# Moving the steps that prepare a batch's edge weights from tiles 12-29 to tiles 18-31

## The edit

The steps of the chain stand behind later tiles: the first (`pick`) behind tile 18 instead of 12, the last (`copy_fades`) behind tile 31 instead of 29. The whole chain spans 13 tiles instead of 17. ScalarE's copy of the own rows (`place`) goes from tile 11 to 17, and its eight row DMAs of an even batch stand behind tiles 19 to 26, one each, instead of behind every second tile from 13 to 27. The instructions are the same.

```diff
--- before.py
+++ after.py
@@ -1083,10 +1083,10 @@
                         V.tensor_scalar(fade_t[:], c.is_tile[:], carry_sum[:], inverse[:, 0:1], ALU.mult,
                                         ALU.mult).then_inc(prep_by_dve, 1)
 
-                    return {0: [same_], 1: [cut_], 13: [add, leak], 14: [forth, back], 15: [last], 17: [carries, bring],
-                            18: [own, full], 19: [shift], 21: [sum_forth], 22: [sum_back, ends_],
-                            24: [pass_sums, carry_sums, bring_sums], 26: [own_sum, sum_full, guard],
-                            27: [invert, weigh, fade]}
+                    return {0: [same_], 1: [cut_], 19: [add, leak], 20: [forth, back, last], 22: [carries, bring],
+                            23: [own, full, shift], 25: [sum_forth], 26: [sum_back, ends_],
+                            27: [pass_sums, carry_sums, bring_sums], 29: [own_sum, sum_full, guard],
+                            30: [invert, weigh, fade]}
 
                 def make_window(k, q, p, by):
                     dve.wait_ge(mm_done, 2 * k + 2)
@@ -1226,9 +1226,9 @@
                         act.wait_ge(prep_by_pe, by_pe(b, "fades"))
                         A(fades[q][:].rearrange("p a t -> p (a t)"), p_fade,
                           ACT.Copy).then_inc(prep_by_act, 1)
-                    steps = {12: pick, 19: probs, 29: copy_fades}
+                    steps = {18: pick, 24: probs, 31: copy_fades}
                     if q == 1:
-                        steps[11] = place
+                        steps[17] = place
                     return steps
 
                 def own_numbers(k, o):
@@ -1241,7 +1241,7 @@
                     act.dma_start(own_rows[OWN_BY_SP + r:OWN_BY_SP + r + 1, :],
                                   d[f"table{layer}"][bass.ds(node, 1), :]).then_inc(own_in, 16)
 
-                OWN_AT = ([s for s in range(13, 29, 2)], [s for s in range(TPB) if s % 4 != 3])
+                OWN_AT = ([s for s in range(19, 27)], [s for s in range(TPB) if s % 4 != 3])
 
                 def batch(k, q, ahead):
                     b = 2 * k + q
@@ -1361,7 +1361,7 @@
                         for a in range(2):
                             m = M(p_fade[:, a * TPB:(a + 1) * TPB], c.to_rows[:, a, :], fade_t[:], start=True, stop=True)
                         m.then_inc(prep_by_pe, 1)
-                    return {13: eT, 15: last, 17: bring, 22: ends_, 24: bring_sum, 27: turn, 28: fades_}
+                    return {19: eT, 20: last, 22: bring, 26: ends_, 28: bring_sum, 30: turn, 31: fades_}
 
                 def batch(b, q, ahead):
                     steps = prep(b + 1, 1 - q) if ahead else {}
```

## The program it belongs to

```python
el = jnp.einsum('nhd,hd->nh', feat, attn_l)
er = jnp.einsum('nhd,hd->nh', feat, attn_r)
e = jax.nn.leaky_relu(el[src] + er[dst], NEG_SLOPE)
m = jax.ops.segment_max(e, dst, num_segments=N)
ex = jnp.exp(e - m[dst])
den = jax.ops.segment_sum(ex, dst, num_segments=N)
a = ex / jnp.maximum(den[dst], 1e-09)
out = jax.ops.segment_sum(a[:, :, None] * feat[src], dst, num_segments=N)
```

## Where the time went without the edit

| | |
|---|---|
| time, median of 3 runs | 3032.67 us (3028.91 to 3034.83) |
| the profiled execution's own time | 3030.83 us |
| its span | 3029.0 us |
| granted TensorE clock, mean | 0.816 |
| busy: PE, DVE, ACT, POOL | 72%, 72%, 34%, 61% |
| first and last gather in the edge stages | 473.8 us, 2629.6 us |

### One profiled run, no edit

One profiled execution on the slowest core, in us unless ns is written; L12 is line 12 of the kernel. 1 busy time (PEld: TensorE's weight loads), 2 busy tenths in 40 slices (PEclk: granted clock), 3 DMA queues, 4 the chain that ended last, 5 costly groups with the idle time before them and its releaser, 6 DMA issues. The chain is left out here.

```text
span 3029.0 us, 70009 instructions
## 1 busy us (share of the span) xinstructions
PE 2180.6 (72%) x10990; PEld 1788.1 (59%) x10990; DVE 2175.2 (72%) x8175; ACT 1043.6 (34%) x2748; POOL 1850.0 (61%) x1956
## 2 busy tenths in 40 slices
PE   7999991566666666666693566666666666679999
PEld 4666661455666565565672455555665655656668
DVE  6777774677777777777763677777877777777742
ACT  3555550233333333333340233333333333344420
POOL 2222226777777777777657777777777777514433
PEclk9999996777777777777795777777777777789999
DMA  4111114444444444444325444444444444312214
GB/s 146 46 46 44 43 43 130 115 114 115 114 115 114 115 115 114 114 115 114 94 81 155 115 114 114 115 114 115 114 114 114 115 115 115 85 56 64 65 32 141
DMA packets 173162, 304.43 MB, mean 101 GB/s; under 512 B 47361, under 2 KB 116509, under 8 KB 172302
## 3 DMA queue, kind: packets, MB, share of 16 engines
q0 software_dynamic: 83616, 225.28, 28.0%
q1 hardware_dynamic: 85374, 74.33, 8.1%
q10 hardware_dynamic: 3824, 1.74, 0.2%
HBM read 268.09 MB, written 33.08 MB: 99 GB/s over the span
## 5 line engine op out<-in xcount | busy, mean ns | idle before, releaser
L900 POOL DMA_INDIRECT rows<-table,idx_now x1638 | 1556.5, 950 | 499.3 <-issue 466.1
L1376 PE MATMUL p_part<-window,scaled 128*128 128x128 f32 x6656 | 1231.9, 350 | 223.3 <-DVE scaled L1097 161.3
L1376 PEld LDWEIGHTS p_part<-window,scaled 128*128 128x128 f32 x6656 | 1105.9, 253 | 313.3 <-ACT acc L1258 200.6
L1258 ACT ACTIVATE acc<-p_part 128x254 f32 x1664 | 638.4, 384 | 1254.9 <-PE p_part L1376 1010.5
L1097 DVE TENSOR_TENSOR scaled<-rows,p_w 128x512 f32<-128x512 f32 x832 | 565.9, 680 | 55.1 <-ACT fades L1227 54.9
L1107 DVE SCALAR_TENSOR_TENSOR acc<-acc,fades,p_part 128x1 f32 x3328 | 559.5, 209 | 50.8 <-ACT acc L1258 34.5
L1093 DVE TENSOR_TENSOR window<-p_w,rel 128x256 f32<-128x256 f32 x832 | 349.5, 420 | 126.5 <-PE p_part L1376 68.7
L464 POOL DMA_INDIRECT er_start<-fe,start_i x49 | 48.9, 999 | 308.0 <-DVE fe L549 308.0
L1327 PE MATMUL p_e<-ident,el 128*128 128x128 f32 x52 | 20.0, 385 | 239.1 <-ACT el L1217 239.1
L638 PE MATMUL p_z<-w1a,xnT 128*128 128x512 f32 x392 | 186.7, 599 | 0.5 <-ACT xnT L584 0.5
L655 PE MATMUL p_fe<-fused,yT 128*128 128x264 f32 x784 | 182.6, 386 | 2.6 <-ACT yT L599 2.6
(11 more groups left out here) (299 smaller groups left out, 2576.4 us busy)
## 6 DMA issues: line engine op xcount, KB each, us to landing
own_rows<-table SPq DMA_DIRECT2D x2496, 1.0 KB
rows<-table,idx_now POOLq DMA_INDIRECT x1638
own_rows<-table ACTq DMA_DIRECT2D x832, 1.0 KB
table<-fe SPq DMA_DIRECT2D x49, 132.0 KB, 1.8
table<-fe_next SPq DMA_DIRECT2D x49, 132.0 KB, 1.9
x_rows<-xm SPq DMA_DIRECT2D x49, 128.0 KB, 1.7
x<-x_rows SPq DMA_DIRECT2D x49, 128.0 KB, 2.2
x<-in_x SPq DMA_DIRECT2D x48, 128.0 KB, 2.1
```

What stands on the lines that cost most here:

```text
L900: nc.gpsimd.indirect_dma_start(out=rows[q][:, s, :], out_offset=None, in_=d[f"table{layer}"], in_offset=bass.IndirectOffsetOnAxis(ap=idx_n ...
L1258: A(c.acc[:, :, bass.ds(at[s % 8] + 1, P - 1)], p_part[s % RING][:, 0:2 * P].rearrange("p (a n) -> p a n", a=2)[:, :, 1:P], ACT.Copy).then ...
L1376: m = M(p_part[s % RING][:, a * P:(a + 1) * P], scaled[:, at, s % 2, a * P:(a + 1) * P], window[:, at, s % 2, :], start=True, stop=True)
```

## On the chip

The kernel needs nearly the same time, 0.18% more.

The kernel became slightly slower: 3035.48 us (median of 14 runs, 3029.58 to 3040.39) against 3029.30 us for the kernel before, measured beside it (14 runs, 3026.39 to 3034.83). The ratio is 1.0018, with a 95% interval of 1.001 to 1.0026. The prediction was 3026 us, faster.

What follows compares the result with a forecast made beforehand. The prediction took GpSimd's gathers to pace both edge stages, unchanged; from 3032.7 us it took 8.6 us for fewer tiles after the last gathers and added 2.2 us for longer fades waits: 3026.3, rounded to 3026 us, range 3019 to 3055.

Steps and rivals of the forecast that it cites:

- GpSimd's pace stays as it was: In both edge stages: the change adds and removes no gather, so GpSimd still sets the pace, 1.25 us a gather.
- Six plain tiles less behind the last gather: After each edge stage's last gather VectorE has six tiles less to do: 4.3 us a stage, 8.6 us in two.
- The wait for the fades grows: At the chain's end VectorE waits 2.1 us instead of 1.0 us a batch; about 2 us lost in the two tails.
- the 3.2 us a pair: ScalarE's copy of el waits 3.2 us per pair of batches for gathered rows; this slack absorbs 2.2 us, leaving 1.0 us.
- The way to slower: Squeezed steps make VectorE or TensorE wait at more places, 1 us a batch: about 3078 us, 3044 us at a third.
- "Slower": Outcome for the whole kernel: the change makes it slower; chance 0.35.
- "within 0.2%": Outcome for the whole kernel: its time stays within 0.2%; chance 0.24.

## Afterwards

### Why the prediction was wrong

The main cause first. In the chain of steps that prepares a batch's weights VectorE waits for ScalarE twice: in the middle for the exponentials, and at the end for the fades, the factors without which it can't scale the next batch's first tiles. After the change it waits 1.9 us a batch more in these two places: 1.1 us more for the fades (54.9 us in 52 batches before, 111.8 us after) and 0.84 us for the exponentials (43.6 us, where there was no such wait). In the first edge stage that made VectorE's path through two batches slightly longer than GpSimd's 63 gathers, which had set the pace. VectorE fell behind the gathers: the start of the chain (ScalarE's copy of `el`) came 2.8 us after the start of a batch's last gather in the fifth batch and 11.4 us after it in the 25th. The head start at the end of the stage, six tiles less to do behind the last gather, for which the steps had been moved, was used up. In the second stage the two paths were nearly equal (2.8 us grew to 4.6 us), and part of the head start was left.

Four runs show it. With ScalarE's exponentials one tile earlier (behind tile 23 for 24) the kernel took 3028.3 us instead of 3035.5 us, and with only the end of the chain one tile earlier 3028.1 us. With one reciprocal of 0.95 us more on VectorE in each batch, 49 us in all, the kernel after rose by 40.6 us, and the kernel before by about 3 us.

Point by point:

- **GpSimd's pace stays as it was.** Right. The gathers of the first stage took 1026.9 us from first to last start before and 1026.2 us after, those of the second 1026.4 and 1026.7 us. The Trainium skill, "Perfetto Trace Analysis", section "What 'DMA-bound' means", says that an issuing engine whose track is solid with DMA slices is bound by descriptor generation and not by data movement. The trace agrees in so far as gathers filled GpSimd's track for 0.95 us of every 1.25 us, while the DMA engines had a busy share of 0.43; what GpSimd does in the 0.95 us no run here shows.
- **Six plain tiles less behind the last gather, 4.3 us a stage, less the longer wait for the fades: 6.4 us in all.** Right in mechanism, and seen as soon as VectorE kept up. With the exponentials behind tile 23, the time from the last gather to VectorE's last `fix` was 82.1 us in the first stage and 48.6 us in the second, before 85.3 and 51.8 us: 3.2 us less in each, 6.4 us in all. The timed runs show less of it, 2.1 us at a ratio of 0.9993 (0.9984 to 1.0002). In the profile of that kernel the gathers of the two stages took 0.5 and 1.4 us longer than before, which takes part of it back; the rest stays open. In the kernel after the time behind the last gather was 89.0 us in the first stage, 3.7 us more than before, and 50.0 us in the second, 1.8 us less.
- **The wait for the fades grows from 1.0 to 2.1 us a batch.** Right: 2.15 us.
- **"In the other batches it is paid from the 3.2 us a pair: 2.2 us of it go, and 1.0 us is left."** This is the step that failed, by a mis-sized term. The wait for the exponentials was missing in it, 0.84 us a batch or 1.7 us a pair, so 3.9 us of new waits stood against a slack taken as 3.2 us. The slack itself was read well: over 11 pairs in each stage it was 3.3 us a pair in the first and 4.0 us in the second. The dictionaries in the diff show where the term comes from: VectorE's `down` stood behind tile 19 and ScalarE's `probs` behind 19 too, and after the change they stood behind 23 and 24. As ScalarE does `probs` behind its copy of tile 24, it waits for that tile's products, which came 1.1 us after it was free.
- **The way to slower: 1 us of further waits a batch, 1.0 us a pair beyond the slack.** This is the mechanism that came: 0.84 us of further waits, and an overrun of 0.86 us a pair in the first stage, 0.18 us in the second. It was given a time of 3078 us, or 3044 us if a third of the overrun came, but that sum counted the 26 pairs of both stages twice. Counted once it gives 26 us for all of the overrun, 3053 us, and 3035 us for a third of it. That the kernel took 3035.5 us is luck in part: the sum starts from 3032.7 us for the kernel before and makes a rise of 2.7 us, while the kernel before took 3029.3 us beside the kernel after and the rise was 6.2 us. "Slower" had a chance of 0.35, and the 0.18% measured lies still inside the band "within 0.2%", which had 0.24. A chain with so many hops between engines, squeezed from 17 tiles to 13, deserved a higher chance of waiting at a second place.

How near the edge it was: either of two small repairs, 0.84 us a batch (exponentials) or 0.36 us a batch (the end of the chain one tile earlier, 3028.1 us), brought the time back to that of the kernel before or just below it (ratios of 0.9993 and 0.9991, the intervals reaching to 1.0002 and 1.0). When both places were squeezed in the kernel before, with the rest of its chain at the old tiles, the waits grew by 1.1 us a batch only, VectorE did not fall behind, and the kernel took 3032.6 us (ratio 1.0011, 1.0001 to 1.002). The full 1.9 us came only with the whole chain squeezed.

TensorE's clock is not the cause. The granted clock from 560 to 1440 us (a mean, as a share of full speed) fell with the change, from 0.77 to 0.72, but it was lowest, 0.70, in the faster kernel with the exponentials behind tile 23. The lines give the busy time of each engine, then the clock, the DMA share and GB/s. The kernel before:

```profile
560.00:1440.00 880.00, 583.19 (x3170) 519.49 (x3170) 685.19 (x2820) 293.45 (x815) 665.73 (x704) 0.77 0.43 115
```

The kernel after:

```profile
560.00:1440.00 880.00, 603.90 (x3139) 533.67 (x3140) 692.18 (x2786) 290.56 (x805) 665.63 (x704) 0.72 0.43 114
```

The kernel with the exponentials behind tile 23:

```profile
560.00:1440.00 880.00, 617.54 (x3170) 546.00 (x3168) 699.17 (x2817) 295.32 (x814) 665.64 (x704) 0.70 0.42 114
```

The same three lines warn of a short cut. The Trainium skill, "Perfetto Trace Analysis", section "Identifying the Most-Contended Engine", takes the engine with the highest occupancy as the bottleneck. Before the change VectorE was busier (685.2 us) than GpSimd (665.7 us), and yet GpSimd paced: 49 us of additional VectorE work cost 3 us. GpSimd's busy time leaves out its own issue, about 0.3 us ahead of each of 704 gathers; with it GpSimd was taken up for nearly all of the 880 us. The measurement decides.

What stays open: the profiled runs of before and after differ by 3.6 us, where the medians differ by 6.2 us, so the two traces show only part of the loss. From the first gather to VectorE's last `fix` the first stage took 3.0 us more and the second 1.4 us less. The slice part behind the second stage, whose code is the same, took 2.3 us more, but it took between 344.9 and 349.9 us in the eight profiles without order, so that is taken as scatter. Of the 3.0 us 2.3 us lie in the last batch of the first stage, where the next layer's features are made: from the scaling of its first two tiles to the last `fix` it took 59.5 us before and 61.7 us after. It took 61.9 us in the kernel with the end of the chain one tile earlier too, which was no slower than the kernel before. Why it was longer was not tried. And VectorE's instructions overlapped less after the change (fewer of them from 560 to 1440 us, 2786 for 2820, of unchanged mean durations, yet 7.0 us more busy time), which adds to its path; the reason wasn't sought.

### What to carry to other kernels

When one engine waits for another in every round, measure that wait as slack, stage by stage, and then add up every new wait that a rescheduling brings on the waiting engine's whole loop, hop by hop, before promising a gain at the end. Look closely at two steps of different engines that stood behind the same tile: one index later meant waiting for that tile's products here, 0.84 us a batch with the chain squeezed and 0.48 us without. To see which engine paces, put a known piece of work into the suspect: if the time takes it up in full, it is that engine, whatever the busy shares say.

### What the runs showed of the hardware that was not expected

Where the own rows are fetched and copied matters more than their size suggests. Tile 0 of every second batch is fetched row by row, by small DMAs of SyncE and ScalarE, and copied by ScalarE. In the kernel after, with eight of ScalarE's row DMAs moved back behind every second tile from 13 to 27 and the copy of the rows back behind tile 11, the kernel took 3054.6 us; with them behind tiles 19 to 26 and the copy behind 17 it took 3035.5 us. One of the row DMAs took 0.22 us of ScalarE's queue (median; the longest 0.61 us) and the copy 0.41 us. The difference showed in small waits of VectorE, for `e` and for ScalarE's copies, 17.3 us more in 22 pairs of batches. Which of the moved parts does it wasn't tried.
